# Pre-adding the last head group's probabilities on GpSimd, with the last weighing between the row sums

**Profiler page.** The page is one execution under the profiler, slowest core; times in us unless marked ns, Lnnn a source line. Parts: engine busy times, 40 slices in busy tenths (PEclk is TensorE's granted clock), DMA queues, the critical chain, the costliest instruction groups (busy, mean ns, idle before and its releaser), DMA issues.

```text
span 975.1 us, 26345 instructions
## 1 busy us (share of the span) xinstructions
PE 948.9 (97%) x8890; PEld 789.3 (81%) x8890; DVE 790.6 (81%) x3291; ACT 642.4 (66%) x996; POOL 533.8 (55%) x512
## 2 busy tenths in 40 slices
PE   7899999999999999999999999999999999999998
PEld 6778888888888888888888778888888888888886
DVE  4789999999999999999998856777777777777775
ACT  3155646565565646555564567888888888888886
POOL 2166877878687777768686755333333333333330
PEclk9699999999999999999999999999999999999999
DMA  5455555646465555646455410000000000000000
GB/s 141 99 145 130 147 144 138 161 120 176 119 159 132 132 150 124 154 122 145 114 131 128 106 30 16 12 12 11 11 11 11 11 11 11 11 11 11 11 12 22
DMA packets 80224, 81.43 MB, mean 84 GB/s; under 512 B 12180, under 2 KB 67508, under 8 KB 80116
## 3 DMA queue, kind: packets, MB, share of 16 engines
q1 hardware_dynamic: 71140, 63.23, 25.0%
q10 hardware_dynamic: 8976, 16.81, 7.3%
HBM read 7.64 MB, written 4.19 MB: 12 GB/s over the span
## 4 chain that ended last, share of the span: by engine, by line
PE 71%; DVE 18%; issue 5%; ACT 2%; DMA 1%; POOL 1%; SPq 1%; ACTq 0%; DVEq 0%; POOLq 0%
PE bank L1110 18%; PE scores_q L1103 14%; DVE scores_q L692 10%; PE bank L1039 5%; PE scores_k L1103 5%; PE bank L1050 4%; DVE qmax L692 4%; PE scores_q L1010 4%; PE scores_q L1013 3%; PE scores_k L1023 3%; PE bank L992 3%; DVE q_lo L676 3%; PE bank L1058 2%; ACT q_hi L522 2%; PE bank L976 1%
## 5 line engine op out<-in xcount | busy, mean ns | idle before, releaser
L692 DVE CUSTOM_DVE_ANT_0 scores_q<-scores_q,mask 128x128 f32<-128x128 f32 x1008 | 323.9, 392 | 19.1 <-PE scores_q L1010 17.5
L786 DVE TENSOR_TENSOR Qstack<-probs,Qstack 128x512 fp32r<-128x512 f32 x256 | 179.5, 702 | 104.3 <-ACT probs L574 102.1
L551 ACT ACTIVATE probs<-scores_k 128x1536 f32<-128x1536 f32 x126 | 183.1, 1453 | 59.2 <-PE scores_k L1025 57.3
L1110 PE MATMUL bank<-Qstack,w_hi 128*128 128x512 f32 x512 | 202.5, 396 | 1.4 <-DVE Qstack L786 1.3
L397 POOL TENSOR_SCALAR_AFFINE_SELECT probs<-probs 128x512 f32<-128x512 f32 x256 | 157.8, 643 | 43.5 <-ACT probs L551 42.3
L572 ACT ACTIVATE Qstack<-scores_q,b_col 128x512 fp32r<-128x512 f32 x192 | 132.5, 690 | 49.5 <-PE scores_q L1103 30.5
L692 DVE DVE_READ_ACCUMULATOR2_ANT qmax<- 128x1 f32 x1024 | 141.6, 138 | 0.7
L541 ACT ACTIVATE O<-bank 128x256 f32<-128x256 f32 x124 | 44.3, 383 | 144.8 <-PE bank L1039 90.0
L574 ACT ACTIVATE probs<-scores_q,b_col 128x512 f32<-128x512 f32 x192 | 130.8, 681 | 0.0
L406 POOL TENSOR_TENSOR probs<-probs 128x512 f32<-128x512 f32 x93 | 117.8, 1284 | 2.6
L1110 PEld LDWEIGHTS bank<-Qstack,w_hi 128*128 128x128 f32 x512 | 96.0, 188 | 26.4 <-ACT probs L574 2.1
(11 more groups left out here) (177 smaller groups left out, 1936.4 us busy)
## 6 DMA issues: line engine op xcount, KB each, us to landing
Qstack<-q_hi SPq DMA_DIRECT2D x248, 128.0 KB, 4.0
rdb<-rden SPq DMA_DIRECT2D x256, 64.0 KB, 2.0
Qstack<-q_lo ACTq DMA_DIRECT2D x120, 128.0 KB, 4.0
X<-in_L_attn_x_bld SPq DMA_DIRECT2D x16, 256.0 KB, 3.0
out<-probs SPq DMA_DIRECT2D x15, 256.0 KB, 2.3
w_raw<-in_L_ffn_w SPq DMA_DIRECT2D x8, 256.0 KB, 2.9
Qstack<-On SPq DMA_DIRECT2D x8, 128.0 KB, 2.4
probs<-in_L_attn_Wq SPq DMA_DIRECT2D x2, 256.0 KB, 4.0
```

The costliest lines, as they stand in the source:

```text
L551: act.activation(Pr[(NG * u + t) % PR][:, 0:PG], bank[:, :, :].rearrange("p a q -> p (a q)"), ACT.Exp).then_inc(exp_done, 1)
L692: ins = dve.tensor_tensor_reduce(part, part, late, 1.0, MASKED, ALU.add, ALU.max, qmax[:, G * t + j, min(a_, 1):min(a_, 1) + 1])
L786: dve.tensor_tensor(h_lo[k % NH], hid[k % NH], h_hi[k % NH].bitcast(F32), ALU.subtract).then_inc(hlo_done, 1)
L1110: ins = pe.matmul(sum_banks[u][:, :], ws[:, k, :], hs[k % NH], start=(k == 0 and m == 0), stop=(k == HC - 1 and m == 2))
```

**Old kernel.**

| | before |
|---|---|
| time, median of 3 runs | 978.97 us (977.31 to 980.63) |
| profiled execution: its own time, span | 976.78 us, 975.1 us |
| TensorE: matmul busy, instructions | 948.9 us (97%), 8890 |
| VectorE busy | 790.6 us (81%) |
| ScalarE busy | 642.4 us (66%) |
| GpSimd busy, instructions | 533.8 us (55%), 512 |
| granted TensorE clock | 0.99 of full speed |

**Reference program.**

```python
q = einsum('bld,dhk->blhk', x, Wq)
latent = einsum('bld,dc->blc', x, Wkv_down)
k = einsum('blc,chk->blhk', latent, Wk_up)
v = einsum('blc,chk->blhk', latent, Wv_up)
attn = einsum('bqhd,bkhd->bhqk', q, k) / sqrt(HD)
attn = softmax(where(mask, attn, neg_inf), axis=-1)
y = einsum('bhqk,bkhd->bqhd', attn, v)
x = x + einsum('bqhd,hdo->bqo', y, Wout)
...
```

**Change tried.** GpSimd adds the second query tile's two blocks for group 3 too, so the sums take 16 matmul records for it in place of 24, in every batch but the last. The sums are split: those of groups 0 to 2 stand before the weighing of group 3, those of group 3 behind it.

```diff
                     sum_probs(i, 2, u)
                     mask_probs(i, 3, u)
+                    sum_probs(i, 3, u)
...
-                def sums(b, u, bank):
-                    for t in range(NG):
-                        if t < NG - 1 and b < B - 1:
-                            pe.wait_ge(summed, (NG - 1) * b + t + 1)
+                def sums(b, u, bank, some=range(NG)):
+                    for t in some:
+                        if b < B - 1:
+                            pe.wait_ge(summed, NG * b + t + 1)
                             blocks = Pr[(NG * u + t) % PR][:, :].rearrange("p (n q) -> p n q", q=P)
                             for s in range(QT):
                                 for j in range(G):
-                                    pe.matmul(bank[C * j:C * j + C, 0:P], one_t[:, NG * s + t, :],
-                                              blocks[:, 3 * G + j if s else 2 * j, :],
-                                              start=(t == 0 and s == 0), stop=False, skip_group_check=True)
+                                    ins = pe.matmul(bank[C * j:C * j + C, 0:P], one_t[:, NG * s + t, :],
+                                                    blocks[:, 3 * G + j if s else 2 * j, :],
+                                                    start=(t == 0 and s == 0), stop=(t == NG - 1 and s == 1),
+                                                    skip_group_check=True)
...
-                            if t == NG - 1:
-                                ins.then_inc(d_ready, 1)
+                        if t == NG - 1:
+                            ins.then_inc(d_ready, 1)
...
-                    sums(i, u, banks[0])
+                    sums(i, u, banks[0], range(NG - 1))
                     pe.wait_ge(o_copied, NG * i + 3)
                     weigh(i, 3, u, banks[1])
+                    sums(i, u, banks[0], (NG - 1,))
```

**Predicted.** The prediction took the chain of waits through TensorE's work at each batch's end as the bound, with VectorE losing more. Growth of 0.44 to 0.7 us, say 0.58, over 31 batches gave 14 to 22 us, likeliest 18: 996 us, range 987 to 1003.

**Effect.** New time over old: 1.0117, so slower.

The changed kernel takes 988.92 us (median of 4 runs, 987.84 to 993.58) against 978.19 us: a ratio of 1.0117 with a 95% interval of 1.0089 to 1.0144, so it is about 10.7 us slower. The profiled execution has a span of 987.2 us, 12.1 us more than before.

The account below looks back on a forecast made before the run.

Parts of the forecast that it names:

- The step that named VectorE's reciprocal as what loses: Batch end: VectorE's 0.96 us reciprocal would start near 314.27 instead of 313.19, making the first maximum about 0.7 us later.
- the weighing can't move forward: Group 3's weighing waits for ScalarE's copy, which ends at 312.73; so it still ends near 313.50, with TensorE idling before it.
- TensorE's term of 0.44 us: Group 3's 16 sum records, added behind the last weighing, start the next batch's scores 0.44 us later.
- the new addition is no obstacle: GpSimd, through with its mask at 311.64, needs 1.28 us for group 3's addition and is done near 312.95.
- the path of the prediction: ScalarE's copy holds the last weighing, group 3's sums follow it, then VectorE's reciprocal; each batch grows 0.44 to 0.7 us.

**Why the prediction was right in its time, and where its account was wrong.**

The main cause: the inverse of the row sums is ready later, because group 3's sums now stand behind the last weighing and also need GpSimd's new addition. In the profiled execution VectorE's reciprocal starts 0.90 us later in each batch (3.10 to 4.01 us after the transposition of the maxima, the point from which each batch is timed here), and as VectorE takes it ahead of the next batch's maxima, these start 0.42 us later (4.47 to 4.89). From there on a batch takes as long as before, and it grows from 16.92 to 17.35 us. The new order alone, without the addition, already took 993.8 us.

The kernel went from 978.2 to 988.9 us; 996 was forecast, with 987 to 1003 as range (18 us on 978.97 makes 997, not 996). The direction and the engine that loses were reasoned rightly. The range held only just: the 10.7 us lie below the 14 to 22 from which it was made. That a batch grew by 0.43 us, beside the forecast's least of 0.44, is chance, for the 0.44 was TensorE's: its next scores start 0.25 us later on average (3.62 to 3.86), and the first maximum does not wait for them: in 27 of 28 batches it follows the reciprocal by 0.87 or 0.88 us.

- *The step that named VectorE's reciprocal as what loses was right.* It was put at 0.7 us a batch and measured 0.42: the reciprocal was to start at 4.18 us and starts at 4.01 on average. Of the 0.90 us by which it is later, 0.41 had been idle time ahead of the first maximum, which waited for the scores.
- *The step "the weighing can't move forward" had the right hold and the wrong size.* It was read from one batch, in which ScalarE's copy, which empties the bank for the weighing, starts 2.26 us after the transposition. In most batches of the kernel before the copy starts at 1.9 to 2.0 us, and the weighing, at 2.75, waited for TensorE itself. In the changed kernel the weighing follows the copy by 0.44 us in every batch, so it did move forward: in a shorter batch of 17.06 us it starts at 2.40, and the next scores at 3.62, as before, so that TensorE's term of 0.44 us is zero there. Moving the copy ahead, so that the weighing starts 0.4 us earlier in a longer batch of 17.5 us, gained nothing (990.6 us), because the addition and VectorE's queue hold the reciprocal at almost the same time.
- *The step "the new addition is no obstacle" was wrong.* In the longer batches, of about 17.5 us, it ends 3.48 us after the transposition, not at 2.86 as forecast, the sums wait for it, and the reciprocal is at 4.25. Even an addition that nothing reads, put into the kernel before, made it 983.9 us (ratio 1.0046, 1.0020 to 1.0073): VectorE's normalisation, which stands ahead of the reciprocal, makes hardly any headway while GpSimd adds. The Trainium skill's page "SBUF — State Buffer", section "Who interferes with whom", says that a VectorE instruction in a two-port mode, which `tensor_scalar` can enter, and a GpSimd instruction exclude each other for a whole instruction; the trace agrees, with one normalising instruction at 1.44 us beside an addition of 1.27 us, and 0.32 us at the least. That these instructions run in that mode is not shown here.
- *A step was missing: the inverse feeds back.* It goes through eight transfers (5.1 to 6.1 us of issue) to the division on GpSimd, in front of the next masks and additions. A later inverse makes the division late: ahead of it GpSimd stood idle in 11 batches of the changed kernel (7.5 us in all) and in 4 of the kernel before (1.1 us). Behind 10 of these 11 waits the next batch's last mask starts later than 0.7 us, at 0.90 for instance instead of 0.31, and the next inverse is late as well. In the 17 of 28 batches without such a mask the first maximum is at 4.73 us on average, against 4.89 for all; so the feedback is worth some 0.16 of the 0.42 us, an estimate from these two means. A run whose division did not wait for the inverse does not settle its size: its batches fell from 17.35 to 17.14 us, but its division was also 0.49 us shorter, and its time (987.7 us, with TensorE's clock lower in most executions) hardly differs from the changed kernel's. The same edit in the kernel before did not shorten the batches (16.92 and 16.97).

The two parts of the change were also timed by themselves, and neither is the cheaper half: the order alone took 993.8 us, the addition alone 1000.3. The eight records saved in each batch do come off, with 0.44 us left of 0.66, and shorten the way to the reciprocal: it starts 2.02 us after ScalarE's copy with 24 records in the new order, and 1.80 with 16 where nothing else holds it.

What stays open: how the 0.90 us divide. In the changed kernel the reciprocal starts 0.77 us after the addition's end in 12 of 28 batches, 1.80 us after ScalarE's copy in 8, and straight behind VectorE's slowed queue, at 3.78 to 3.79 us, in the other 8. These three lie so close that taking one away shows little. Where masks and additions came earlier, in the run whose division did not wait, the reciprocal followed the copy by 1.80 us in all 28 batches and the first maximum was still 0.22 us later than before: so much the order, the path of the prediction, costs by itself there. What the addition, the slowed normalisation and the feedback add to it one by one is not shown.

**What to carry to other kernels.**

Ask of a small reduction at a batch's end when its result is needed, not how much work it is: here 0.22 us of matmul records were saved and the value that the next engine takes first came 0.90 us later. Follow that value all the way round, through transfers and other queues, to where it is made again; a loop that fits into the period with little to spare turns a small delay into a new bound. And read a wait from several periods before building on it: one batch of the timeline had the copy 0.35 us later than most.

**What the runs showed of the hardware.**

An addition on GpSimd can hold up an instruction of VectorE until it ends. In a batch of 17.06 us VectorE's second normalising instruction ends 0.08 us after the addition that runs beside it; it takes 1.44 us, and the shortest such instruction takes 0.32. All 64, before and after (ns min/median/max):

```profile
L658 DVE TENSOR_SCALAR xx<-X,mv,rstd x64: 324/346/792, 6.9 to 531.1; 128x128 f32<-128x128 f32 x64
```

```profile
L659 DVE TENSOR_SCALAR xx<-X,mv,rstd x64: 324/667/1443, 6.9 to 542.1; 128x128 f32<-128x128 f32 x64
```

GpSimd's additions themselves took 1,279 ns in the mean, no longer than the 1,284 ns before: the loss shows on VectorE's side alone.

TensorE's granted clock fell to 0.50, the 1.2 GHz level, for some 13 us near the attention's end in some executions. Stretches of the changed kernel with a division that does not wait for the inverse (us, PE busy, PEclk, DMA share, GB/s):

```profile
550.00:553.00 3.00, 2.87 (x73) 1.00 0.75 185
553.00:556.00 3.00, 3.00 (x47) 1.00 0.05 13
556.00:558.00 2.00, 1.78 (x10) 1.00 0.30 82
558.00:560.00 2.00, 1.99 (x7) 0.50 0.39 106
```

TensorE had been busy for 7.65 of the 8 us before.
